# Attention's sums and ELU halves on ScalarE with the low weights first, and a feed-forward laid out feature by feature with its weights turned in the last layer's first phase

### What is the reference?

```python
# graph attention: h = layernorm(x) @ W; al, ar = h @ a_l, h @ a_r
e = jnp.exp(-jax.nn.leaky_relu(al[src] + ar[dst], negative_slope=0.1))
rowsum = jax.ops.segment_sum(e, src, num_segments=N)
h_prime = jax.ops.segment_sum(e[:, None] * h[dst], src, num_segments=N)
x = x + jax.nn.elu(h_prime / (rowsum[:, None] + EPS))
...
# quantised feed-forward, 1024 -> 384 -> 1024; act_qdq: one scale for the whole tensor, from its largest value;
# lpbq_dequant: weights to 4 bits, a scale for every 32
x = act_qdq(layernorm(x))
up = act_qdq(x @ lpbq_dequant(w_up).T)
gate = act_qdq(x @ lpbq_dequant(w_gate).T)
sig = fixed_qdq_u16(jax.nn.sigmoid(gate))
gate = act_qdq(gate * sig)
o = act_qdq(gate * up)
out = o @ lpbq_dequant(w_down).T   # added to x
```

### What does the change do?

In attention the sum of the two sides moves from one VectorE operation of 128x1280 to ten ScalarE operations of 128x128; the lower ELU half moves to ScalarE, as exp(-relu(-x)), with a negated reciprocal from VectorE; VectorE's stages are reordered so that the low weights of a later tile stand between the reciprocal and the ELU, and the splitting of h is spread over two steps. The hidden phase issues its two kinds of stores in turn instead of all of one kind first. In the last neighbour phase TensorE turns each quantised weight tile, ScalarE and VectorE split it, and the two halves are stored ready for use; its loops are unrolled. The feed-forward is written anew: products have the weights as the stationary side and up to 418 nodes as the moving side, so that gate, up and o come out with features on the partitions and o needs no turning; ScalarE takes the scaling of the quantisations and VectorE the rounding; gate's quantisation and sigmoid stand beside up's products; the scale of o is applied with the last addition.

```diff
 # hidden phase, stores
-            for t in range(T):
-                sp.dma_start(g.turned_dram[t]..., graph.counts[:, :, t * P:(t + 1) * P]).then_inc(s_turned_out, 16)
             for t in range(T):
                 sp.wait_ge(s_flipped, GROUPS * t + GROUPS)
                 sp.dma_start(g.counts_dram[t], blocks[t % 2]).then_inc(s_counts_out[t % 2], 16)
+                sp.dma_start(g.turned_dram[t]..., graph.counts[:, :, t * P:(t + 1) * P]).then_inc(s_turned_out, 16)
 # attention, VectorE
-            def add_sides(t, p, m):
-                dve.wait_ge(s_left, t + 1)
-                ...
-                link(dve.tensor_tensor(sums[:], left, right, ALU.add))
-                link(dve.scalar_tensor_tensor(leaky[:, p], sums[:], NEG_SLOPE, sums[:], ALU.mult, ALU.max))
+            def leak(t, p, m):
+                dve.wait_ge(s_sums, t + 2)
+                dve.scalar_tensor_tensor(leaky[:, p], sums[:], NEG_SLOPE, sums[:], ALU.mult, ALU.max).then_inc(s_leaky, 1)
...
-                dve.tensor_scalar(below[:], ps_h[:, p, :], inv[:, p:p + 1], 0.0, ALU.mult, ALU.min).then_inc(s_below, 1)
+                link(dve.tensor_scalar(neg_inv[:, p:p + 1], inv[:, p:p + 1], -1.0, None, ALU.mult))
...
-            pipeline(dve, T, [(diagonal, 0), (finish, 4), (low, 2), (add_sides, 1), (h_lows, 1), (route, 5)])
+            pipeline(dve, T, [(diagonal, 0), (invert, 4), (low, 2), (finish, 4), (pad, 2), (leak, 1), (h_lows_first, 1), (h_lows_rest, 2), (route, 5)])
 # attention, ScalarE
             def elu_parts(t, p, m):
-                act.wait_ge(s_below, t + 1)
+                act.wait_ge(s_inv, 3 * t + 6)
+                act.wait_ge(s_x1, 2 * t + 1)
+                act.activation(below[:], ps_h[:, p, :], ACT.Relu, scale=neg_inv[:, p:p + 1]).then_inc(s_elu_parts, 1)
                 act.activation(above[:], ps_h[:, p, :], ACT.Relu, scale=inv[:, p:p + 1]).then_inc(s_elu_parts, 1)
-                act.activation(below[:], below[:], ACT.Exp).then_inc(s_elu_parts, 1)
+                act.activation(below[:], below[:], ACT.Exp, scale=-1.0).then_inc(s_elu_parts, 1)
+
+            def add_sides(t, p, m):
+                act.wait_ge(s_left, t + 1)
+                act.wait_ge(s_leaky, t + 1)
+                for j in range(T):
+                    ins = act.activation(sums[:, j, :], ps_left[:], ACT.Identity, bias=g.sides[:, j, 1:2])
+                ins.then_inc(s_sums, 1)
...
-            pipeline(act, T, [(elu_parts, 4), (root, 4), (high, 2), (exponent, 1), (h_highs_rest, 1), (exps_of, 5), (take_turned, 4)])
+            pipeline(act, T, [(elu_parts, 4), (high, 2), (h_highs_rest, 2), (add_sides, 1), (h_highs_first, 1), (root, 4), (exponent, 1), (h_highs_some, 1),
+                              (exps_of, 5), (take_turned, 4)])
 # last neighbour phase (n == 1)
-                    sp.dma_start(g.w_rows_dram[:, here, :], rows[:, here, :]).then_inc(s_rows_out, 16)
+                        sp.wait_ge(s_w_turned, t + 1)
+                        sp.dma_start(g.w_t_dram[t], flat(w_turned[:]).bitcast(F32)).then_inc(s_w_out, 16)
...
+                        dve.tensor_tensor(w_turned[:, 1, :], ps_turn[:], w_turned[:, 0, :].bitcast(F32), ALU.subtract).then_inc(s_w_turned, 1)
-                pipeline(dve, T, [(keep, 2), (quantise_weights, 3)], last_apart=True)
+                pipeline(dve, T, [(keep, 2), (w_low, 4), (quantise_weights, 3)], unrolled=True)
...
+                    if t:
+                        act.wait_ge(s_w_out, 16 * t)
+                    act.activation(w_turned[:, 0, :], ps_turn[:], ACT.Copy).then_inc(s_w_turn_high, 1)
...
+            def turn_w(t, p, m):
+                if t < g.w_tiles:
+                    pe.wait_ge(s_quant, 7 * (t + 1))
+                    if t:
+                        pe.wait_ge(s_w_turned, t)
+                    for k in range(K):
+                        last = pe.transpose(ps_turn[:, k * P:(k + 1) * P], rows[:, t, k * P:(k + 1) * P], g.ident[:])
+                    last.then_inc(s_w_turn, 1)
+            pipeline(pe, T, [(multiply, 1), (turn_w, 4)] if n else [(turn, 0), (multiply, 1)], unrolled=n == 1)
 # feed-forward: SPANS are three spans of up to 418 nodes; SIDE = 9 units a side; KI = 3; STEPS = 24
+            load_x3(0)
+            load_x3(1)
+            load_w(0)
+            load_x3(2)
+            for c in range(1, KI):
+                load_w(c)
+            for n in range(SLOTS, T + SLOTS):
+                load_x3(n)
+ # GpSimd: the other 6 weight tiles, once the first three have landed
...
+            def pre(t):   # ScalarE: norm and scale in one; VectorE then rounds, TensorE turns halves, both split
+                act.wait_ge(s_x3[t % SLOTS], 16 * (t // SLOTS + 1))
+                act.activation(x3[:, t % SLOTS, :], x3[:, t % SLOTS, :], ACT.Identity, bias=in_shift[:, t:t + 1], scale=in_scale[:, t:t + 1]).then_inc(s_pre, 1)
...
+            def product(u, first, end):
+                side, a, b, i = UNITS[u]
+                if first == 0:
+                    if u >= 4:
+                        pe.wait_ge(s_kept, u - 3)
+                        pe.wait_ge(s_measured, u - 3)
+                    pe.wait_ge(s_w[side * KI + i], 16)
+                    pe.wait_ge(s_low, 2 * last_tile(b) + 2)
+                for n in range(first, end):
+                    k, (l, r) = n // 3, TERMS[n % 3]
+                    ins = pe.matmul(ps_ring[:, u % 4, 0:b - a], w_gu[:, side * KI + i, r, k, :], q_t[:, l, k, a:b], start=n == 0, stop=n == STEPS - 1)
...
+            for u in range(SIDE, 2 * SIDE):   # up's units, with the levels (scales) of gate between them
...
+            def gated(i):   # VectorE, three times 128x1250, beside up's products
+                link(dve.tensor_scalar(sig[:, i % 2, :], sig[:, i % 2, :], S_MAX / 65536.0, ROUND / 65536.0, ALU.min, ALU.add))
+                link(dve.scalar_tensor_tensor(gate[:, i, :], sig[:, i % 2, :], ROUND / 65536.0, gate[:, i, :], ALU.subtract, ALU.mult))
+                link(dve.tensor_reduce(part_c[:, i:i + 1], gate[:, i, :], AX, ALU.max, apply_absolute_value=True))
...
+            def together(i):   # VectorE, three times 128x1250, after up's scale
+                link(dve.tensor_scalar(up[:, i, :], up[:, i, :], factor[:, 3:4], ROUND, ALU.mult, ALU.add))
+                link(dve.scalar_tensor_tensor(gate[:, i, :], up[:, i, :], ROUND, gate[:, i, :], ALU.subtract, ALU.mult))
+                link(dve.tensor_reduce(part_o[:, i:i + 1], gate[:, i, :], AX, ALU.max, apply_absolute_value=True))
...
+                    for n, (l, r) in enumerate(TERMS):   # last product: o comes untransposed, 18 matmuls a tile as before
+                        for a in (0, 1):
+                            ins = pe.matmul(ps_ring[0:wide(t), 2 * (t % 2) + a, :], o_t[:, l, k, t * P:t * P + wide(t)],
+                                            blocks[:, a * (HALF // P):(a + 1) * (HALF // P), :],
+                                            start=(k == 0 and n == 0), stop=(k == KI - 1 and n == 2))
```

More of the change, by code:

```diff
@@ L84, in chain, with pipeline @@
     return link
[L87 removed]
+def pipeline(eng, count, stages, pairs=None, last_apart=False, unrolled=False):
     deepest = max(lag for _, lag in stages)
@@ L100, in step @@
                 stage(t, t % 2, t // 2)
-    if pairs is None and first >= end:
+    if unrolled or pairs is None and first >= end:
         for s in range(count + deepest):
@@ L778, in route @@
             def route(t, p, m):
+                if isinstance(t, int) and t == 0:
+                    dve.wait_ge(s_gate, 32)
                 dve.wait_ge(s_logits, t + 1)
@@ L1312, in _, with store_turned @@
                     at += width
[L1313 to L1319, removed]
-                    sp.dma_start(g.w_rows_dram[:, here, :], rows[:, here, :]).then_inc(s_rows_out, 16)
-                sp.wait_ge(s_rows_out, 48)
+                def store_turned(t, p, m):
+                    if t < g.w_tiles:
+                        sp.wait_ge(s_w_turned, t + 1)
+                        sp.dma_start(g.w_t_dram[t], flat(w_turned[:]).bitcast(F32)).then_inc(s_w_out, 16)
+                for t in range(T + 4):
+                    if 4 <= t < T:
+                        load(t, t % 2, t // 2)
+                    if t >= 4:
+                        store_turned(t - 4, t % 2, t // 2)
+                sp.wait_ge(s_w_out, 16 * g.w_tiles)
             else:
@@ L1692, in feed_forward_phase @@
     KI = I // P
-    BLOCKS = D // P
+    HK = K // 2
+    GROUPS = -(-N // HALF)
+    STEP = -(-N // GROUPS)
+    STEP += STEP % 2
+    SPANS = [(a, min(a + STEP, N)) for a in range(0, N, STEP)]
+    SIDE = GROUPS * KI
+    UNITS = [(side, a, b, i) for side in (0, 1) for a, b in SPANS for i in range(KI)]
+    STEPS = 3 * K
+    SLOTS = 3
+    PIECES = [(0, 1), (1, 2)] + [(t, min(t + 2, T)) for t in range(2, T, 2)]
     with ExitStack() as ctx:
         sb, ps, sem = makers(ctx, nc, "ffn")
[L1696 to L1713, removed]
-        ps_scale = ps("ps_scale", [P, HALF])
```

(196 more changed lines are left out.)

335 lines of the change are left out of this document (163 added, 172 removed).

### Where does the old version spend its time?

How to read it: one execution, slowest core, us unless ns; L and a number is a source line. 1 busy time by engine, 2 the same in 40 slices (tenths; PEclk the granted TensorE clock), 3 DMA queues, 4 the chain that set the end, 5 groups by cost and what they waited for, 6 DMA issues and landing times. The chain is left out here.

```text
span 1757.9 us, 18199 instructions
## 1 busy us (share of the span) xinstructions
PE 1391.7 (79%) x6208; PEld 1072.4 (61%) x6209; DVE 836.9 (48%) x1259; ACT 363.8 (21%) x464; POOL 68.2 (4%) x75
## 2 busy tenths in 40 slices
PE   1999539889605999947997999959949999579528
PEld 1777427777502444425885888847838888469517
DVE  6999156777420212125533222134645444355575
ACT  5222253334301111103113111120021000112100
POOL 0000002111021000000100000000000000000000
PEclk9999869989756999977998999979979999789759
DMA  4100732332256355546626434345445333510002
GB/s 167 36 26 15 225 128 74 134 101 73 81 90 210 144 203 203 216 191 239 232 115 224 126 125 128 108 191 188 159 175 187 137 129 119 206 45 0 0 0 117
DMA packets 83434, 231.39 MB, mean 132 GB/s; under 512 B 8724, under 2 KB 35622, under 8 KB 76085
## 3 DMA queue, kind: packets, MB, share of 16 engines
q1 hardware_dynamic: 77253, 210.37, 34.1%
q0 software_dynamic: 3488, 11.54, 2.0%
q10 hardware_dynamic: 2640, 8.80, 1.2%
HBM read 155.30 MB, written 75.39 MB: 131 GB/s over the span
## 5 line engine op out<-in xcount | busy, mean ns | idle before, releaser
L166 PE MATMUL neighbour_ps_out<-w_sage,neighbour_feat_t 128*128 128x512 f32 x960 | 227.3, 398 | 18.4 <-DVE w_sage L149 15.9
L166 PE MATMUL aggregate_ps_own<-w_sage,aggregate_feat_t 128*128 128x512 f32 x960 | 221.7, 390 | 0.0
L166 PEld LDWEIGHTS neighbour_ps_out<-w_sage,neighbour_feat_t 128*128 128x128 f32 x960 | 183.9, 193 | 58.2 <-issue 15.9
L1648 PE MATMUL aggregate_ps_sum<-neighbours,aggregate_counts 128*128 128x512 f32 x800 | 189.1, 396 | 36.3 <-DVE aggregate_counts_rest L1591 36.3
L166 PEld LDWEIGHTS aggregate_ps_own<-w_sage,aggregate_feat_t 128*128 128x128 f32 x960 | 179.5, 188 | 36.8
L1648 PEld LDWEIGHTS aggregate_ps_sum<-neighbours,aggregate_counts 128*128 128x128 f32 x800 | 153.1, 192 | 69.4 <-DVE aggregate_counts_rest L1591 37.1
L166 PE MATMUL attend_ps_h<-hidden_split,attend_weights 128*128 128x512 f32 x600 | 152.5, 416 | 6.3 <-DVE attend_weights L742 6.3
L166 PEld LDWEIGHTS attend_ps_h<-hidden_split,attend_weights 128*128 128x128 f32 x600 | 119.6, 201 | 35.4 <-DVE attend_weights L742 6.5
L592 PE MATMUL hidden_ps_h<-w_gnn,hidden_normed_t 128*128 128x512 f32 x480 | 138.0, 418 | 0.0
L1603 DVE TENSOR_TENSOR aggregate_work<-aggregate_work,aggregate_ps_own 128x1024 f32<-128x1024 f32 x20 | 24.4, 1222 | 150.8 <-PE aggregate_ps_own L166 150.8
L592 PEld LDWEIGHTS hidden_ps_h<-w_gnn,hidden_normed_t 128*128 128x128 f32 x480 | 85.1, 193 | 13.3
(11 more groups left out here) (282 smaller groups left out, 1675.0 us busy)
## 6 DMA issues: line engine op xcount, KB each, us to landing
expert_w_t<-in_L_ffn_W SPq DMA_DIRECT2D x16, 2048.0 KB, 9.5
aggregate_feat_t<-nodes_t_dram SPq DMA_DIRECT2D x20, 1024.0 KB, 6.4
aggregate_counts_raw<-turned_dram SPq DMA_DIRECT2D x20, 640.0 KB, 4.0
nodes_t_dram<-neighbour_feat_t SPq DMA_DIRECT2D x10, 1024.0 KB
nodes_t_dram<-aggregate_out_t SPq DMA_DIRECT2D x10, 1024.0 KB, 8.3
neighbour_feat_t<-nodes_t_dram SPq DMA_DIRECT2D x10, 1024.0 KB, 4.8
aggregate_work<-in_L_gnn_W_self SPq DMA_DIRECT2D x16, 512.0 KB, 4.5
turned_dram<-graph_counts SPq DMA_DIRECT2D x10, 640.0 KB, 7.4
```

What stands on the lines that cost most here:

```text
L166: last = pe.matmul(out[:, a:b], left(l, k), right(r, k)[:, a:b], start=start and n == 0, stop=stop and n == 2)
L1648: last_mm = pe.matmul(ps_sum[:, a:a + HALF], left[:, j, :], nodes[:, j, r, a:a + HALF], start=start, stop=stop)
```

### What were the times without the change?

| | before |
|---|---|
| median of 3 runs | 1760.05 us |
| the profiled execution, own time / span | 1759.89 / 1757.9 us |
| PE busy (TensorE products) | 1391.7 us, 79% |
| PEld busy (weight loads) | 1072.4 us, 61% |
| DVE busy (VectorE) | 836.9 us, 48% |
| ACT busy (ScalarE) | 363.8 us, 21% |
| POOL busy (GpSimd) | 68.2 us, 4% |
| mean granted TensorE clock | 0.895 |

### What was predicted before the run?

Feed-forward stages were taken as serial, its products bound by TensorE, attention's starts as waiting for VectorE. 62 + 17 - 20 = 59 us less gave about 1701 us, range 1680 to 1726, chance of faster 0.94.

### Did it help?

Change in run time: -4.0%.

After the change the kernel takes 1688.38 us, the median of 4 runs (1685.73 to 1692.38), beside 1758.37 us of the kernel before: a ratio of 0.9604, 95% interval 0.9580 to 0.9628. The profiled execution took 1687.84 us, its span is 1686.0 us.

A forecast was written before the change was run, and what follows sets the result against it.

The forecast's parts named there:

- The stage between the products, 38.6 us less: Feed-forward's third stage, 59.6 us, whole-tensor quantisation: gate's part moves beside up's products, about 21 us stay, 38.6 us go.
- The stage ahead of the first product, 18.7 us less: Feed-forward's first stage, 42.7 us: only load, first scale and four node tiles stay before the first product, estimated 24 us.
- The products, 3 us less: Feed-forward's second stage, 91.9 us, bound by TensorE: 432 matmuls for 480, 2% fewer columns, about 3 us less.
- The last product, 2 us less: Feed-forward's last stage: without turning o the last product sheds 2 us.
- the 62 us forecast: Feed-forward, four stages in a row: their savings together about 62 us.
- Attention's period from 21.9 to about 19 us, 17 us in all: Attention: VectorE sheds work and a wait, TensorE's work then sets about 19 us; six periods give some 17 us.
- The last neighbour phase, 20 us more: Last neighbour phase pays: seven turns among TensorE's products, about 7 us, and some 13 us more at its end.

### Why was the prediction right?

The kernel was predicted 59 us faster and became 70 us faster by the medians. Main cause: the feed-forward phase went from 240.5 to 185.1 us, and 27 us of that is gate's quantisation and sigmoid, which VectorE and ScalarE now do beside up's products. With that part put behind the products again the stage between the products grew from 19.7 to 46.8 us and the kernel took 1712.6 us, 24.3 us more.

- **The stage between the products, 38.6 us less: right.** It fell from 59.6 to 19.7 us. The forecast named the overlap alone and took in the cheaper operations only through its count of what is left. The run with gate behind the products splits the 39.9 us into 27.1 us overlapped and 12.8 us saved by cheaper work: before, a quantisation was three passes of VectorE of 2.17 to 2.23 us over 128x3840, after it is a scaling on ScalarE and one rounding on VectorE, or, for up, one pass of 0.88 us for each 128x1250. The product of gate and up and the search for its largest value did not shrink, 4.17 and 4.16 us before and three times 1.47 us each after; they are 8.8 us of the 19.7 us left. The Trainium skill, in "VectorE: DVE Perf Modes", section "Mode 2×_2P — use both read ports for one tensor", says that an fp32 `tensor_scalar` gets double rate and a `tensor_tensor` does not; the trace agrees, 2.17 us against 4.17 us over the same 128x3840.
- **The stage ahead of the first product, 18.7 us less: right.** The weights now come ready, turned and split. It fell by 17.8 us, from 39.3 to 21.5 us, and TensorE's work there from 17.5 to 8.7 us. No run undoes this part alone.
- **The products, 3 us less: wrong in sign, +1.6 us.** The forecast rested on 2% fewer columns; 2% of 91.9 us are 2 us, not 3 us. TensorE's busy time fell by 0.7 us only, from 91.87 to 91.20 us, and where it stood still for 0.03 us in this stage it now does so for 2.3 us (93.50 - 91.20). The prediction took the pace of a running stage for all of it. At the later pace, 156 matmuls in 29.64 us, the first 72 with their 12 half turns of 0.44 us would take 19.0 us; they took 23.7 us (1522.41 to 1546.15), 4.7 us more. Node tiles still arrive there: TensorE waits 0.51 and 1.74 us for a tile's halves, the second time behind a 7.14 us load. And the granted clock was 0.50, the 1.2 GHz level, up to the first product, TensorE having worked 8.7 of 21.5 us there; the first six matmuls took 2.43 us where six later take 1.15 us. A slow start is not new, though: before the change the first 48 matmuls took 9.83 us and 48 later ones 8.35 us. In the four other kernels with this feed-forward unaltered the stage took 92.8 to 95.6 us, so the saving came in none.
- **The last product, 2 us less: wrong, +0.7 us.** TensorE's part did shrink, from 44.88 to 43.46 us. But the node tiles are no longer kept: each is loaded again into one of three places, after the output that stood there is stored. The prediction left that chain out. Chain and timeline of the changed kernel, in order of start:

```profile
1672.40 4.66 DMA out<-ffn_x
...
1677.08 4.09 DMA ffn_x<-x_dram
...
1681.26 1.28 DVE L1934 SCALAR_TENSOR_TENSOR ffn_x<-ffn_ps_ring,ffn_step,ffn_x 98x1024 f32<-98x1024 f32 x1 [4.17 <-DMA ffn_x<-x_dram]
```

  The last product is done at 1679.07 us (1635.61 + 43.46), its addition waits to 1681.26 us for the tile. In the four other kernels with this feed-forward unaltered the last addition waited likewise, and the stage took 49.6 to 51.2 us, where it had taken 49.7 us before the change. So the feed-forward gave 55.4 us of the 62 us forecast.
- **Attention's period from 21.9 to about 19 us, 17 us in all: right, in part by luck.** Over six periods it went from 21.7 to 18.5 us, 19.3 us in all. Putting the sum of the sides back on VectorE made a period 20.2 us (attention 5.0 us longer), putting the ELU back ahead of the low weights 20.4 us (attention 9.1 us longer). So both the moved work and the order count, but what each gives alone, 10.0 and 11.1 us over the six periods, does not add up. What the moved lower ELU half gives, 1.28 us of VectorE a tile less a 0.15 us negation, was not run alone. The luck is in the last of the six periods, 24.8 us before and 18.3 us after. Before, VectorE waited 2.99 us for a store and cleared a tile for 0.91 us, ahead of the last low weights, and TensorE waited for those:

```profile
441.96 0.91 DVE L736 MEMSET attend_x_t<- 128x1024 f32 x1 [2.99 <-DMA x_dram<-attend_x_t]
...
446.41 16.12 PE L166 MATMUL attend_ps_h<-hidden_split,attend_weights 128*128 128x512 f32 x60 [6.30 <-DVE attend_weights L742]
```

  The change also moves this clearing behind the low weights, which the forecast did not count. Without these 3.9 us the six periods gave some 15.4 us, 1.6 us less than forecast.
- **The last neighbour phase, 20 us more: right.** It took 18.7 us more: 12.2 us of that stand at its end, where about 13 us were forecast, and 6.5 us ahead of it, where the turns among the products were put at about 7 us. With the old neighbour and feed-forward phases under the changed attention the kernel took 1723.6 us, which fits the two groups adding up.
- **Left out: the end of the hidden phase and the rest of attention.** The step that failed is the list of what the change touches: the reordered stores were in the diff and got no term. With them in the old order the hidden phase ended 7.3 us later (attention's first load at 238.1 instead of 230.8 us) and the kernel took 6.0 us more. A further 7.4 us of attention's 26.7 us lie outside the six periods. Counted along the trace, the first product came 8.0 us sooner after the phase's first load, the three periods behind it took 1.0 us longer, and what follows the six was 0.4 us shorter. But with h split in one step as before, the first product came 5.9 us later, attention took only 1.4 us longer and the kernel 1688.5 us, the same; so most of this start is not itself the cause. The phase's first small product came 1.1 us after its first load where it had come 4.0 us after it, in that run too; this was not undone alone, and what the 7.4 us rest on is open.

The experts came out 2.6 us shorter, with no change to them; in the other kernels that were run, they took 281.8 to 285.5 us with that same code, so this is left as spread. Two errors lean against each other: 6.6 us too much for the feed-forward, some 16 us too little for hidden and attention together. The sum held because its three large terms did.

### What carries over to other kernels?

Where a scale over a whole tensor stands between two products, split the tensor so that one half's scale, rounding and function run beside the other half's products; here that was worth 27 us of a 59.6 us stage, twice what cheaper operations gave. A store that frees a buffer should not stand behind bulk stores that are needed only later, on the same queue; here the two kinds in turn were enough for 6 us. An operation moved to a less busy engine joins that engine's order: the moved sum shortened the later periods and held up the first product by 5.6 us (21.3 us after the phase's first load, 15.7 us with the sum back on VectorE). Price every line of a diff that reorders loads or stores, and count an earlier start as a gain only once the engine that carries the phase is seen to end sooner.

### What did the hardware show that I had not expected?

A tiny operation of VectorE took ten times as long beside GpSimd. The routing's 128x8 operation with two tensors in SBUF, in the changed kernel beside GpSimd's product of the weights, and later with GpSimd at rest:

```profile
340.41 2.94 POOL L810 TENSOR_TENSOR attend_leaky<-attend_leaky,attend_counts 128x1280 f32<-128x1280 f32 x1 [15.93 <-ACT attend_leaky L826]
...
341.12 2.25 DVE L787 SCALAR_TENSOR_TENSOR attend_ranked<-attend_exps,attend_exp_max,attend_order 128x8 f32<-128x8 f32 x1
...
432.63 0.23 DVE L787 SCALAR_TENSOR_TENSOR attend_ranked<-attend_exps,attend_exp_max,attend_order 128x8 f32<-128x8 f32 x1
```

It takes 2.25 us and ends at 343.37 us, 0.02 us after GpSimd's operation; alone it takes 0.23 us. The two operations ahead of it, with one tensor each, took 0.16 us in the same stretch. The Trainium skill, in "SBUF — State Buffer", section "SBUF: two separate sides", says that VectorE and GpSimd share a pair of ports as an exclusive lock, also for a VectorE operation with two SBUF inputs; the trace agrees. About 2 us of VectorE's 18.5 us period go there; before the change too, the operation took 2.15 us beside GpSimd.

One operation became dearer by moving: the sum of the sides takes 1.48 us as one VectorE operation and 2.69 us as ten of ScalarE (349.57 to 352.26 us).
